# Attention: where the turn of the row maxima, one row-maximum product and the rows' copy stand in their engines' orders

**Profile.** One profiled execution on the slowest core, in us unless ns is written; L12 is line 12 of the kernel. 1 busy time (PEld: TensorE's weight loads), 2 busy tenths in 40 slices (PEclk: granted clock), 3 DMA queues, 4 the chain that ended last, 5 costly groups with the idle time before them and its releaser, 6 DMA issues.

```text
span 618.4 us, 8810 instructions; the slowest of 8 cores (609.3 to 618.4 us)
## 1 busy us (share of the span) xinstructions
PE 597.7 (97%) x3175; PEld 495.4 (80%) x3175; DVE 440.3 (71%) x635; ACT 382.9 (62%) x618; POOL 125.0 (20%) x148
## 2 busy tenths in 40 slices
PE   6999999999999999999999999999989999999996
PEld 4888999888886777777777777776768878899996
DVE  4674334553456887897897898896686887987777
ACT  2463223223168988988988988889862036874772
POOL 3100000000030202202201110011084415945005
PEclk9999999999999999999999999999999999989999
DMA  8266978672346944835854762600035016123002
GB/s 237 75 198 207 270 208 242 187 239 106 133 139 178 240 102 99 197 77 135 186 119 103 163 127 79 138 19 17 19 106 189 0 31 206 30 74 122 1 2 102
DMA packets 62018, 78.87 MB, mean 128 GB/s; under 512 B 10100, under 2 KB 44788, under 8 KB 61848
## 3 DMA queue, kind: packets, MB, share of 16 engines
q1 hardware_dynamic: 60104, 72.89, 43.3%
q0 software_dynamic: 1872, 5.43, 2.9%
HBM read 51.96 MB, written 26.29 MB: 127 GB/s over the span
## 4 chain that ended last, share of the span: by engine, by line
PE 76%; DVE 11%; ACT 6%; issue 3%; DMA 3%; SPq 0%; DVEq 0%; ACTq 0%
PE a_ps L587 16%; PE a_ps L590 8%; PE a_ps_m L192 6%; PE a_ps L238 6%; PE a_ps L239 6%; PE a_ps L722 6%; PE a_ps L721 6%; PE a_ps L720 6%; PE f_ps_b L1276 3%; PE f_ps_a L1257 3%; PE f_ps_f L1239 3%; PE f_ps_i L1298 2%; PE p_ps L1067 2%; ACT x L249 1%; DMA o_raw<-in_x 1%
## 5 line engine op out<-in xcount | busy, mean ns | idle before, releaser
L226 DVE TENSOR_REDUCE a_mx<-a_ps_m 128x1 fp32r<-128x1024 f32 x96 | 117.1, 1220 | 31.1 <-PE a_ps_m L192 31.1
L266 DVE TENSOR_TENSOR a_pl<-x,xt 128x1024 fp32r<-128x1024 f32 x96 | 117.9, 1228 | 18.9 <-ACT xt L257 18.8
L249 ACT ACTIVATE x<-a_ps 128x1024 f32<-128x1024 f32 x96 | 98.0, 1021 | 27.9 <-PE a_ps L239 24.1
L257 ACT ACTIVATE xt<-x 128x1024 fp32r<-128x1024 f32 x96 | 101.7, 1059 | 2.8
L587 PE MATMUL a_ps<-vd,xt 128*128 128x512 f32 x288 | 88.3, 395 | 0.0
L238 PE MATMUL a_ps<-a_q,a_k 128*128 128x512 f32 x192 | 76.4, 398 | 0.9 <-ACT x L249 0.9
L720 PE MATMUL a_ps<-xt,vd 128*128 128x512 f32 x192 | 75.5, 393 | 0.5 <-ACT x L284 0.5
L722 PE MATMUL a_ps<-a_pl,vd 128*128 128x512 f32 x192 | 75.6, 394 | 0.0
L721 PE MATMUL a_ps<-xt,vd 128*64 128x512 f32 x192 | 75.6, 394 | 0.0
L239 PE MATMUL a_ps<-a_q,a_k 128*128 128x512 f32 x192 | 75.4, 393 | 0.0
L587 PEld LDWEIGHTS a_ps<-vd,xt 128*128 128x128 f32 x288 | 54.6, 191 | 12.0 <-issue 0.3
(11 more groups left out here) (177 smaller groups left out, 1033.7 us busy)
## 6 DMA issues: line engine op xcount, KB each, us to landing
qk_scr<-x SPq DMA_DIRECT2D x24, 512.0 KB, 3.1
a_q<-qk_scr SPq DMA_DIRECT2D x36, 256.0 KB, 5.8
a_k<-qk_scr SPq DMA_DIRECT2D x36, 256.0 KB, 6.4
wp<-in_L_conv_w_qkv SPq DMA_DIRECT2D x8, 768.0 KB, 6.7
v_scr<-x SPq DMA_DIRECT2D x24, 256.0 KB, 3.1
vd<-v_scr SPq DMA_DIRECT2D x12, 512.0 KB, 8.2
w_scr<-xt POOLq DMA_DIRECT2D x8, 509.2 KB, 4.1
rb<-rec_scr SPq DMA_DIRECT2D x12, 256.0 KB, 4.1
```

The source lines that it names most:

```text
L226: dve.reduce_max(att.mx[:, r, c:c + 1], att.ps_m[:, :], axis=AX.X).then_inc(att.max_read, 1)
L249: act.activation(att.prob[:, s % RP, :], att.ps_s[:, s % RS, :], ACT.Exp, scale=1 / math.sqrt(D)).then_inc(att.exp_done, 1)
L257: act.activation(att.ph[:, s % RP, :], att.prob[:, s % RP, :], ACT.Copy).then_inc(att.hi_done, 1)
L266: dve.tensor_tensor(att.pl[:, w, :], att.prob[:, w, :], f(att.ph[:, w, :]), ALU.subtract).then_inc(att.lo_done, 1)
```

**Starting point.**

| what | value |
|---|---|
| time, median of 3 (lowest to highest) | 619.32 us (618.7 to 619.55) |
| the profiled execution's own time | 621.38 us |
| its span, slowest core (6); all cores | 618.4 us; 609.3 to 618.4 |
| granted clock, cores 0 to 7 | 0.987 0.993 0.993 0.988 0.998 0.996 0.996 0.992 |
| PE busy | 597.7 us (97%) |
| DVE busy | 440.3 us (71%) |
| ACT busy | 382.9 us (62%) |
| share of the last chain | PE 76%, DVE 11%, ACT 6%, issue 3%, DMA 3% |

**Task.**

```python
# layer 0, the part in which the change acts (768 channels, 1024 tokens, 12 heads of 64)
t = gn(x).reshape(B, C, N).transpose(0, 2, 1)
q, k, v = (t @ w_qkv + b_qkv)              # per head [1024, 64]
attn = einsum('bhnd,bhmd->bhnm', q, k) * 64 ** -0.5
attn = softmax(attn, axis=-1)
o = einsum('bhnm,bhmd->bhnd', attn, v)
x = x + (o @ w_proj + b_proj)
# layer 1: a filter in the frequency domain, not touched
```

**Modification.** On TensorE the turn moves from the end of step c = 2 behind the scores of step c = 3, and in that one step the row-maximum product moves from between the halves of the values to behind both. On ScalarE the copy of the turned rows moves from behind the high part of that step to between its exponential and its high part. Nothing is added or left out.

```diff
                 if s + LEAD_S < LAST:
                     scores_step(pe, att, s + LEAD_S)
+                if c == TURN + 1 and s // NT + 1 < HEADS:
+                    turn_max_step(pe, att, identr, s // NT + 1)
                 for n in range(2):
 
-                    if n == (c > TURN) and s + LEAD < LAST:
+                    if n == (c > TURN) and c != TURN + 1 and s + LEAD < LAST:
                         row_max_step(pe, att, s + LEAD)
                     weighted(s, n)
-                if c == TURN and s // NT + 1 < HEADS:
-                    turn_max_step(pe, att, identr, s // NT + 1)
+                if c == TURN + 1 and s + LEAD < LAST:
+                    row_max_step(pe, att, s + LEAD)
 
         @block.scalar
...
                 if c != 0 and s + 2 < LAST:
                     exp_step(act, att, s + 2)
+                if c == TURN + 1 and g + 1 < HEADS:
+                    shift_rows(act, att, g + 1)
                 if s + 2 < LAST:
                     high_step(act, att, s + 2)
...
-                if c == TURN + 1 and g + 1 < HEADS:
-                    shift_rows(act, att, g + 1)
```

**Forecast.** The prediction took TensorE to set attention's pace: 8.6 us of waits removed, less 2.2 us given back, is 6.4 us, taken as 6 for small new waits. It forecast 613.3 us, 8 in 10 between 611.0 and 616.3.

**After the run.** The edit hardly moved the run time (-0.29%).

| | before | after |
|---|---|---|
| time, median (lowest to highest) of 22 | 619.78 us (618.06 to 678.96) | 617.79 us (615.92 to 621.53) |
| ratio to before, 95% interval | 1 | 0.9971 (0.9957 to 0.9984) |
| the profiled execution: time, span of its slowest core | 621.38 us, 618.4 us | 616.61 us, 614.6 us (core 0) |
| granted clock, mean of the cores | 0.993 | 0.991 |
| first to last product of the values, core 1 | 261.2 us | 259.9 us |

The change makes the kernel faster, by 0.3% (1.8 us by the ratio), where 6 us were forecast. The last three lines of the table are starts of L720's products and core 1's span (609.4 and 609.9 us).

The account below looks back on a forecast made before the run.

Parts of the forecast that it names:

- TensorE sets the pace: In attention TensorE issues a product every 0.23 us, twelve a step, 2.77 us; a gain there goes through to the end.
- the two waits: In attention, the turn's 5.5 us over 11 heads and the next row-maximum product's 3.1 us over 9: 8.6 us on the path.
- cover both waits: Turn four products, 0.9 us, later covers its usual 0.5 us wait; six products, 1.4 us, cover the 0.27 us copy.
- ScalarE's high part comes later: In the changed step, ScalarE's high part comes about 1 us later; VectorE reads it after the next reduction, so nothing follows.
- VectorE's extra product: L805, 1.22 us, in heads 3, 5, 7 and 9: step 5's row-maximum product waits some 0.55 us, 2.2 us in all.
- Small new waits of step 4: Step 4 of attention, margin about 0.1 us: allowance that lowers the forecast gain from 6.4 to 6 us.
- The way to the other side: Crowded row-maximum products wait 0.9 us in every head, values delayed, end about 621 us; slower by over 0.2%: 0.03.

**Why the prediction was wrong.**

The change moves three things in one step of each head: TensorE's small product that turns the row maxima into rows (the turn), ScalarE's copy of these rows, and the row-maximum product behind them. The prediction put the kernel at 613.3 us (611.0 to 616.3); it took 617.79 against 619.78, so it was faster, but by a third of the forecast. **The cause of the small gain:** the waits that the change removes were worth 3.7 us of TensorE's time in attention (with turn and copy moved and the row-maximum product of step 3 left in its place, first to last product of the values took 257.5 us, where the old order takes 261.2), and the third piece, that product behind both halves of the values, gave 2.4 us of it back through one VectorE product in four heads (with that product moved one step ahead, the changed order too took 257.5 us, and without the move 259.9). 1.3 us are left, and the ratio of 0.9971 (0.9957 to 0.9984) is 1.8 us with 1.0 to 2.7. What the kernel gained beyond the 1.3 us is not shown; cores whose first head was held up by stores gained 2.2 us in attention (263.1 to 260.8 or 261.0), which may be it.

- That TensorE sets the pace, and a gain in attention goes through to the end: right. The part behind the last product of the values took 169.8 us before and 169.9 after on core 1.
- That the two waits, the turn's of 5.5 us for the last reduction and the row-maximum product's of 3.1 us for the rows' copy, are together 8.6 us on the path: **this step failed.** 5.5 and 3.1 us are idle time of the weight loads, not of the products. A load is normally made during the product ahead, so it may come one product, 0.23 us, late before a product does; the turn with 0.53 us listed came 0.26 us late. With only the rows' copy moved, the listed 3.1 us turned out as 1.7; the turn's listed 5.0 us on core 1 as 2.0, by the step from there to turn and copy moved (259.5 to 257.5 us).
- That the turn behind the scores and the earlier copy cover both waits: right; neither is in the trace after.
- That ScalarE's high part comes later and nothing follows from it: right; no product of the values waits for it.
- That in heads 3, 5, 7 and 9 the row-maximum product of step 5 waits some 0.55 us behind VectorE's extra product, 2.2 us in all, and in the others not: right in mechanism and place, 0.60 us (0.49 and 0.11 behind it), 2.4 us. The term weighs so much, two thirds of the gross gain of 3.7 us, because that gross gain is less than half of the 8.6 us expected.
- Small new waits of step 4, 0.4 us: none on core 1; the weights of its row-maximum product are loaded 0.09 us late, and the product starts on time.
- The way to the other side, a wait of 0.9 us in every head: did not happen; of the ten heads that have such a product in step 5, six have no wait.

Had the 8.6 us been read from the starts of the products (3.7 us in core 1's trace of before), the same sum would have been 3.7 - 2.2 = 1.5 us, and the forecast about 618 us.

**What to carry to other kernels.**

Price a wait of TensorE by the starts of the products around it, less the usual distance, not by the idle time of the weight load: a small wait that is listed there may be worth half, or nothing. When a product moves closer to the next user of its single buffer, add up what the reader's engine does between the two, also the instruction that comes only in some rounds; here moving that instruction, or not moving the product, was worth another 2.4 us of attention beside the 1.3 us of the whole change. And try the pieces of a reordering one by one: the third was not needed once the first two had moved.

**What the runs showed that was not expected.**

The two better orders end at the same stretch, 257.5 us, with different instructions in different places; what is left there on core 1 is 22.3 us a head and about 1.0 us in the last head, where TensorE's values wait twice for ScalarE's copies of sums. A load may wait 0.24 us with no delay of its product, and a product that did not wait may still be followed 0.08 us late when its load came just in time (0.54 us for the two row-maximum products of step 3 in the old order, where 0.46 is usual). And an order can make a delay from elsewhere dearer: where TensorE's scores of the first head came 0.8 to 1.1 us late, attention became 1.9 us longer in the old order (263.1 against 261.2) and about 1.0 in the new (260.8 to 261.0 against 259.9), since in the old order the turn then came 0.61 us late where it is otherwise 0.10.
